# Summing the exponentials of sixteen heads on TensorE instead of VectorE

**Profile.** How to read it: one execution, slowest core, us unless ns; L and a number is a source line. 1 busy time by engine, 2 the same in 40 slices (tenths; PEclk the granted TensorE clock), 3 DMA queues, 4 the chain that set the end, 5 groups by cost and what they waited for, 6 DMA issues and landing times.

```text
span 204.1 us, 3098 instructions; the slowest of 8 cores (200.3 to 204.1 us)
## 1 busy us (share of the span) xinstructions
PE 166.2 (81%) x1178; PEld 94.5 (46%) x1178; DVE 149.4 (73%) x300; ACT 105.7 (52%) x223; POOL 50.0 (24%) x73
## 2 busy tenths in 40 slices
PE   7987749269798691598789579899999997999964
PEld 2573625123686571575232011234555453776943
DVE  2699999998779999423449999938999993230371
ACT  5456246016157682242648746318999995221450
POOL 5348067400015584000005755200000001400000
PEclk9999967955889999559999999999999999999988
DMA  5214970000000000000000000000000000000001
GB/s 126 87 25 93 205 244 1 0 3 0 3 3 0 2 0 0 0 0 3 0 0 2 0 0 3 0 0 0 3 2 0 3 0 0 2 3 0 0 0 51
DMA packets 2851, 4.41 MB, mean 22 GB/s; under 512 B 1426, under 2 KB 2132, under 8 KB 2836
## 3 DMA queue, kind: packets, MB, share of 16 engines
q1 hardware_dynamic: 2688, 4.11, 8.4%
q10 hardware_dynamic: 148, 0.10, 0.2%
HBM read 3.89 MB, written 0.32 MB: 21 GB/s over the span
## 4 chain that ended last, share of the span: by engine, by line
PE 46%; DVE 45%; ACT 5%; issue 3%; POOL 0%; DVEq 0%; PEldq 0%; POOLq 0%
PE PB L1102 15%; DVE prob L796 10%; DVE conv L734 10%; PE PB L1189 4%; PE PB L1093 4%; DVE half_sum L695 4%; DVE rnorm L674 3%; PE PB L898 2%; DVE top L688 2%; DVE x L650 2%; DVE h L839 2%; DVE small L668 2%; PE PB L1053 2%; PE PB L1137 2%; PE PB L994 2%
## 5 line engine op out<-in xcount | busy, mean ns | idle before, releaser
L796 DVE TENSOR_SCALAR prob<-t,adder_pack 128x512 f32<-128x512 f32 (+1 forms) x86 | 33.0, 463 | 4.5 <-ACT t L565 4.4
L1102 PE MATMUL PB<-products,adder_pack 128*32 128x512 f32 x104 | 30.6, 604 | 0.4 <-ACT products L553 0.4
L1102 PE MATMUL PB<-prob,adder_pack 128*32 128x512 f32 x152 | 30.6, 597 | 0.0
L553 ACT ACTIVATE products<-PB,n3a 128x512 f32<-128x512 f32 x52 | 30.2, 895 | 0.5 <-DVE t L844 0.5
L1093 PE MATMUL PB<-prob,adder_pack 128*32 128x512 f32 (+1 forms) x86 | 25.8, 567 | 4.5 <-DVE prob L796 4.5
L796 DVE TENSOR_SCALAR prob<-t2p,adder_pack 128x512 f32<-128x512 f32 x33 | 23.9, 784 | 0.0
L393 POOL TENSOR_TENSOR conv<-conv,h 128x512 f32<-128x512 f32 x10 | 14.0, 1396 | 37.7 <-DVE h L839 37.3
L553 ACT ACTIVATE products<-t2p,n2a 128x512 f32<-128x512 f32 x27 | 17.6, 715 | 9.7 <-PE PB L1093 7.3
L1093 PE MATMUL PB<-products,adder_pack 128*32 128x512 f32 (+1 forms) x66 | 21.7, 568 | 0.4 <-ACT products L553 0.4
L734 DVE SCALAR_TENSOR_TENSOR conv<-hid,ffn_pack,conv 128x256 f32<-128x256 f32 x32 | 20.0, 693 | 0.0
L1102 PEld LDWEIGHTS PB<-prob,adder_pack 128*32 128x32 f32 x152 | 13.2, 108 | 5.7 <-issue 1.7
(11 more groups left out here) (255 smaller groups left out, 314.7 us busy)
## 6 DMA issues: line engine op xcount, KB each, us to landing
late_pack<-in_late SPq DMA_DIRECT2D x1, 864.0 KB, 11.6
ffn_pack<-in_ffn SPq DMA_DIRECT2D x1, 594.0 KB, 5.4
ffw<-in_dw SPq DMA_DIRECT2D x1, 576.0 KB, 8.4
adder_pack<-in_adder SPq DMA_DIRECT2D x1, 407.5 KB, 9.9
attn_pack<-in_attn SPq DMA_DIRECT2D x1, 386.0 KB, 5.6
bias_rows<-in_mask SPq DMA_DIRECT2D x1, 320.0 KB, 6.5
x_raw<-in_x SPq DMA_DIRECT2D x2, 128.0 KB, 2.8
bias_rows<-postab SPq DMA_DIRECT2D x8, 32.0 KB
```

What stands on the lines that cost most here:

```text
L553: act.activation(slot[:, 0:PX] if len(src.shape) == 2 else slot, src, ACT.Abs, bias=bias, scale=0.5).then_inc(unit_act, 1)
L796: dve.tensor_scalar(slot[:, 0:PX] if len(src.shape) == 2 and src.shape[-1] == PX else slot, src, w, None, ALU.max).then_inc(unit_dve, 1)
L1102: ins = mm(PB[P1 * j:P1 * j + P1, 3], sel32[:, P1 - 1 - u % P1:2 * P1 - 1 - u % P1], slot, start=False, stop=False, tile_position=(0, P1 * ...
```

**Old kernel.**

| | us |
|---|---|
| three timed runs, median (lowest to highest) | 206.58 (205.53 to 206.62) |
| span of the profiled execution, slowest core | 204.1 |
| spans of its eight cores | 200.3 to 204.1 |
| TensorE busy | 166.2 (81%) |
| VectorE busy | 149.4 (73%) |
| ScalarE busy | 105.7 (52%) |
| VectorE, the eight reductions of line 695 | 7.7 |

**Computes.**

```python
attn = jnp.einsum('bhid,bhjd->bhij', qn, kn) * scale[None]
attn = attn + bias[None]
attn = (attn.reshape(Bw // nW, nW, nh, N, N) + mask[None, :, None]).reshape(-1, nh, N, N)
attn = jax.nn.softmax(attn, axis=1)
o = jnp.einsum('bhij,bhjd->bhid', attn, v).transpose(0, 2, 1, 3).reshape(Bw, N, C)
o = o @ out_w.T
...
x = rs1[None, :, None, None] * x_temp + _ln_nchw(o, gamma1, beta1)
```

**Modification.** In both images the sum over the heads moves: TensorE multiplies `prob` by the identity and accumulates in PSUM, two heads (256 columns) at a time, in eight matmuls, so that two partial sums per query remain; VectorE adds those two from PSUM. The reductions and the addition of the halves on VectorE go. `reorder(0)` moves ahead of `head_reciprocal(1)` in VectorE's list, and ten `keep_warm` matmuls become two.

```diff
             def head_reciprocal(b):
 
-                for s in range(2):
-                    dve.wait_ge(exp_act, RG * b + 2 * s + 2)
-                    for p in range(2):
-                        own.mark(dve.tensor_reduce(half_sum[:, b, s, WT * p:WT * p + WT], prob[:, b, 2 * s:2 * s + 2, p].rearrange("k r h i -> k i r h"), AX.XY, ALU.add))
-                own.wait()
-                own.link(dve.tensor_tensor(rsum[:, b], half_sum[:, b, 0], half_sum[:, b, 1], ALU.add))
+                dve.wait_ge(heads_pe, b + 1)
+                own.link(dve.tensor_reduce(rsum[:, b].rearrange("k (p i) -> k p i", p=2), bank(b, 0)[:, 0:PX].rearrange("k (p h i) -> k p i h", p=2, h=2), AX.X, ALU.add))
                 own.link(dve.reciprocal(rsum[:, b], rsum[:, b]))
...
             dve.tensor_reduce(pw2_sum[:, :], pw2m[:].rearrange("p m o -> p o m"), AX.X, ALU.add).then_inc(pw2_dve, 1)
+            reorder(0)
             head_reciprocal(1)
-            reorder(0)
             probabilities(1, range(0, 1))
...
+            def sum_heads(b):
+
+                for r in range(RG):
+                    pe.wait_ge(exp_act, RG * b + r + 1)
+                    for h in range(0, HG, 2):
+                        ins = mm(bank(b, 0)[:, 0:PX], ident, prob[:, b, r, :, h:h + 2], start=r + h == 0, stop=r == RG - 1 and h == HG - 2)
+                ins.then_inc(heads_pe, 1)
+
...
             score(1)
-            pe.wait_ge(exp_act, RG)
+            sum_heads(0)
             attend(0, 0)
-            keep_warm(3, 2)
             less_maximum(1)
             attend(0, 1)
-            keep_warm(3, 8)
+            sum_heads(1)
+            keep_warm(3, 2)
             project(0)
```

More of the change, by code:

```diff
@@ L172, in build @@
         prob = sb("prob", [PAIR, B, RG, 2, HG, WT])
-        half_sum, rsum = sb("half_sum", [PAIR, B, 2, 2 * WT]), sb("rsum", [PAIR, B, 2 * WT])
+        rsum = sb("rsum", [PAIR, B, 2 * WT])
         ot, ot_sum = sb("ot", [C, B, PX]), sb("ot_sum", [C, B, 2])
@@ L228, in build @@
         ls_act, t3_act, xw_pool, raw2_dve, wide_pool, x4p_pool, py2_pool = (sem(n) for n in ("ls_act", "t3_act", "xw_pool", "raw2_dve", "wide_pool", "x4p_pool", "py2_pool"))
-        pad_act, lpu_pe, x1_act, x1_dve, qk_pe, v_pe, sq_act, nrm_pe, nrm_act, kn_dve, qbd_dve, qn_dve, qbd_act, vbd_act, score_pe, top_dve, sub_pe, exp_act, \
+        pad_act, lpu_pe, x1_act, x1_dve, qk_pe, v_pe, sq_act, nrm_pe, nrm_act, kn_dve, qbd_dve, qn_dve, qbd_act, vbd_act, score_pe, top_dve, sub_pe, exp_act, heads_pe, \
             prob_dve, pv_pe, ot_act, ot_dve, mean_dve, proj_pe = (sem(n) for n in (
                 "pad_act", "lpu_pe", "x1_act", "x1_dve", "qk_pe", "v_pe", "sq_act", "nrm_pe", "nrm_act", "kn_dve", "qbd_dve", "qn_dve", "qbd_act", "vbd_act", "score_pe",
-                "top_dve", "sub_pe", "exp_act", "prob_dve", "pv_pe", "ot_act", "ot_dve", "mean_dve", "proj_pe"))
+                "top_dve", "sub_pe", "exp_act", "heads_pe", "prob_dve", "pv_pe", "ot_act", "ot_dve", "mean_dve", "proj_pe"))
         lsq_act, var_pe, sd1_act, res_act, x2_dve, hid_pe, hid_act, dense_pe, prod_act, sum_pool, h2_act, h2_dve, h23_act, y_pe = (sem(n) for n in (
```

**Forecast.** It took an engine-to-engine chain from scores to probabilities as the bound. Image 0's 2.2 us delay feeds image 1's reciprocal, 3.1 to 6.7 us later, less 0.7 and about 1.5 us: 209.2 us, range 207.0 to 211.5.

**After the run.** New time over old: 1.017, so slower.

The changed kernel took 210.25 us (median of four runs, 209.34 to 210.49), the kernel before 206.51 us beside it. The ratio is 1.017, with a 95% interval of 1.0117 to 1.0222: slower by 3.7 us. Its profiled execution, the longest of the four, took 210.49 us, with a span of 208.7 us on the slowest core.

What follows compares the result with a forecast made beforehand.

Steps and rivals of the forecast that it cites:

- this delay: Image 0: sums queue behind image 1's scores on TensorE, so the probabilities start near 42.2 us, 2.2 us later than before.
- The unit price: TensorE: 0.45 us per f32 matmul of 256 columns at the high clock, 3.6 us for the eight of an image.
- The short reduction from PSUM: VectorE, image 0, after TensorE's sums and before the reciprocal: estimated at 0.4 us.
- VectorE would idle and nothing absorb the delay: VectorE idles as image 1's maxima stand behind image 0's probabilities; the delay passes on whole to the depthwise chain.
- the start of the reciprocal: Image 1: sums start near 49.8 us, end between 53.4 and 57 us; reciprocal 3.1 to 6.7 us later than 50.66 us.
- The 0.7 us that it took off: Image 1: subtracted from the reciprocal's delay because the reorder now comes ahead of it on VectorE.
- the sum: Total: image 1's reciprocal 3.1 to 6.7 us later, less 0.7 us for reorder and about 1.5 us for clock; 209.2 us.
- a clock that recovers earlier: Image 1, TensorE's granted clock, half speed in 44.0 to 46.5 us before: earlier recovery gives about 1.5 us back.
- The way to no loss: TensorE keeps full clock through both images; less_maximum, projection, spread shrink some 2 us; near 206.6 us; within 0.5% given 0.15.

**Why the prediction was right, and which term it lacked.**

**The main cause is the place of image 0's sums in TensorE's order.** The change put them behind image 1's last biases and scores, so that they started only when the scores had ended, and with 3.7 us of matmuls behind that the probabilities of image 0 came 2.28 us later (9.30 us behind the first subtraction of the maximum, 7.02 before; medians of the eight cores). With the eight matmuls merely moved ahead of those biases and scores the ratio to the kernel before was 1.006 (1.0024 to 1.0093) against 1.017 (1.0117 to 1.0222) for the change, and the probabilities came 0.5 us earlier than before the change. With image 0's sums back on VectorE alone the kernel took 206.26 us, ratio 0.998, but there a second cost, the pause told below, had gone as well. The prediction gave 2.2 us for this delay and named this mechanism: right.

**The unit price was right.** The prediction took 0.45 us per matmul of 256 f32 columns from the dense convolution, 3.6 us for eight; the eight took 3.67 to 3.72 us for image 0. The short reduction from PSUM was estimated at 0.4 us and took 0.42.

**That VectorE would idle and nothing absorb the delay was right.** It waited 7.09 us for the sums. From the first step of the depthwise chain to the end the median core took 142.72 us after the change and 142.77 before.

**Image 1 came out as forecast in kind, but the time shows no loss from it alone.** The prediction placed the start of the reciprocal 3.1 to 6.7 us later, depending on the clock. Counted from the first subtraction of image 0's maximum in the slowest cores of the two traces it came 3.8 us later (56.23 less 34.81 us, against 50.66 less 33.03), in that range but below its middle. The 0.7 us that it took off, because VectorE now reorders image 0's output first, came too: from the reciprocal to the probabilities 0.98 us in place of 1.65 in these cores. The granted clock was 0.50 in the three microseconds ahead of the sums, which took 4.09 us. Within image 1's stages the medians show 0.92 us lost. Yet with image 1's sums alone on TensorE the time did not differ from before (ratio 0.998, 0.9946 to 1.0016). The opposite run does not settle it: with image 1 alone back on VectorE its stage was as short as before and the pause was gone, but four cores then ran the projection and what follows more slowly, core 0 at a granted clock of 0.52, and the two runs took 210.27 and 210.55 us.

**The step that failed is the sum: it lacked a term.** It came to about 2.6 us, and 3.7 us were measured. Missing was a pause of 0.8 to 1.3 us inside the last `attend` of image 1 (its product with the values), four matmul instructions from its end in all eight cores; it holds up everything behind it, and the stretch in which it lies, from `spread(0)` to `hidden(0)`, grew from 1.68 to 2.74 us. With the opening warming matmuls cut into four each, which only moves later instructions back by 54 places, the pause was gone in all eight cores and that stretch was 1.69 us again. The ratio went to 1.011, from two runs, and its interval of 1.0035 to 1.0181 overlaps that of the change; so the traces show that the pause went, and the time does not show by itself what it cost.

**One term was mis-sized.** The prediction took off 1.5 us for a clock that recovers earlier, and named no row for it. Anything near it was to be had only in the slowest core of the trace before, where the granted clock was 0.79 and then 0.53 in this stretch: 3.12 us from the probabilities to the spread and 2.22 us from there to hidden, 1.2 us together above the 2.49 and 1.68 us that other cores and kernels reached. The other seven cores had 2.73 and 1.68 us already. The change made the first 2.49 us, so 0.24 us came back in the median.

**That the forecast came so near is in part luck.** With what was measured the sum is about 3.8 less 0.7 less 0.24 plus 1.06, 3.9 us. The missing pause and the small gain from the clock, 2.3 us together, were made up in part by image 1's delay of 3.8 us, which was 1.1 us below the middle of its wide range.

**The way to no loss did not come in this kernel.** It asked for a full clock through both images, and in the slowest core the granted clock was 0.50 ahead of image 1's sums. Where single cores did keep the full clock, with image 0's sums moved ahead, image 1 took 6.96 us from subtraction to probabilities, against 7.62 before the change.

What stays open: with both edits, the sums moved ahead and the stream shifted, the ratio is 0.993 (0.9894 to 0.9968). The profiled execution of that kernel took 207.3 us, and its stage from the first subtraction to the depthwise chain is 25.69 us, no shorter than the 25.33 before, so it does not show where the gain lies. The two edits together also won more (1.017 to 0.993) than the sum of each alone (to 1.006 and to 1.011) would give; the intervals of the single steps are wide enough for that, and it was not followed further.

**What to carry to other kernels.**

When work moves to another engine, price its place in that engine's list as well as its own duration: the same eight matmuls lost 2.28 us behind unrelated work and gained 0.5 us ahead of it. Read a term such as a clock recovery from all cores, not from the slowest one of a single trace. After adding instructions to an engine, look in the new trace for idle time that no semaphore explains, at the same instruction in every core.

**What the runs showed of the hardware.**

TensorE, it seems, can run out of instructions. Where nothing held them the two products with the values (64 matmul instructions and as many weight loads each) went through in 0.85 and 0.86 us, and in the changed kernel a pause of 0.8 to 1.3 us followed at one fixed instruction, in all cores; 54 more instructions at the program's start removed it. In the stretch of 3.0 us that holds the pause DMA moved 5 GB/s, some 16 KB. The profile's instruction queue q8 has nine transfers of together 0.15 MB, some 16 KB each, so this is one of them. With the stream shifted, the stretch of the same matmuls had none. That the transfer came too late is inferred from this, not seen directly, and the trace holds one thing against its simplest form: the transfer was over before the pause began. The slowest core's stretch up to its landing, and the pause (61.17 to 62.44 us):

```profile
59.70:60.93 1.23, 1.23 (x62) 1.11 (x65) 0.45 (x2) 0.00 (x0) 0.00 (x0) 1.00 0.06 13
60.95:62.44 1.49, 0.22 (x24) 0.05 (x7) 0.38 (x1) 0.00 (x0) 0.00 (x0) 1.00 0.00 0
```

In all eight cores the pause began 0.2 to 0.5 us after the landing and ended 1.3 to 1.6 us after it. What passes between the landing and the first instruction no run shows.

The Trainium skill's page "Runtime: NRT & Kernel Launch", section "Instruction fetch mechanics", says that an engine's instructions are loaded in blocks of 16 KiB, 256 instructions, while the current ones run, and that crossing a block's edge is mostly hidden. The size agrees with the 16 KB here; if the pause is such an edge, as inferred above, the hiding does not hold in this place, where 0.8 to 1.3 us are on the path.

The clock can make a stage of the same work longer in one core than in the next of the same execution: with image 1 alone on VectorE, core 0 took 6.7 us at a granted clock of 0.52 (mostly 1.2 GHz) from the first projection to hidden(0), core 5 took 4.6 us at 1.00 (2.4 GHz), both behind about 2 us of idle time.
